# LayerNorm variances on ScalarE, loops written out and new instruction orders in a cross-attention and FFN kernel

## The chip, the core and the metric

The kernel runs on one core of a Trainium2 chip. The metric is the device time of one execution in microseconds (us). A core has five engines with a queue of instructions each: TensorE (PE, matmuls; PEld is its weight load), VectorE (DVE), ScalarE (ACT), GpSimd (POOL) and SyncE (SP), which issues the DMAs. Each takes its own queue strictly in order; between engines there are only semaphores.

## What is computed

For each of 16 batches of 256 rows and 512 columns (the reference, cut to its core):

```python
x = x + xattn(layernorm(x), ctx, ctx)      # per batch of 256 rows
x = x + ffn(layernorm(x), ...)
# xattn(q, k, v), dk = 512
scaled = einsum('bsd,bse->bde', q, k) / sqrt(dk)
attn = softmax(scaled, axis=1)
out = einsum('bde,bse->bsd', attn, v)
# ffn(x): weights of 4 bits, scales for each group of 128
gate_up = einsum('bsh,oh->bso', x, w_gu)           # 512 -> 2 * 1408
h = silu(gate) * up
y = einsum('bsi,hi->bsh', h, w_down)               # 1408 -> 512
return y / sqrt(mean(y * y) + 1e-6)
```

layernorm has no weights and an epsilon of 1e-5 under the root.

## The kernel before

**Tiling.** Two batches (b = 0, 1) make a macro of 512 rows; there are MACROS = 8. A row tile is 128 rows: J = 2 of them in a batch (index j), RT = 4 in a macro (rt). D = 512 is G = 4 groups of 128, the inner width of 1408 is T = 11 tiles (t). Values are split into a high part and the rest (`xn_hi`, `xn_lo`, `h_hi`, `h_lo` and so on), rounded for TensorE's fp32r, and `three_passes` (lines 336 to 338) multiplies high by high, low by high and high by low.

**Weights.** Once, in the prologue, `decode(c)` (five operations on VectorE, c = 0 to 2 gate and up, 3 to 5 down) turns the packed words into codes; `turn_weights(c)` multiplies them on TensorE by an identity or, for down, by `diag` (made by GpSimd's `diagonals`) into the four banks psD; ScalarE's `copy_weights(c, k)` and VectorE's `down_rest(c, k)` write the results out.

**Attention of batch b of macro a.** LayerNorm 1 is `ln1` on VectorE (bn_stats, memset, bn_aggr, then the variance times D plus epsilon, by a tensor_scalar on two columns, line 712), `rstd_1` on GpSimd (a power of minus one half) and `normalise1` on VectorE; `xn_high` on ScalarE and `xn_low` on GpSimd split the result, `ctx_high` and `ctx_low` the context. `scores(a, b, e)` for e = 0 to 3 go by turns into two banks (psA; psG for a = 0, b = 1); then `maximum` (VectorE), `exponent` (ScalarE, exp and its high part), `exp_low` (GpSimd). `turn_ctx` transposes the context, `ctxT_high` and `split_ctxT` evict it with 1/sum from `inverse_sums`. `mix(a, b, j, e)`, three matmuls each, make the output; `residual` adds x into x2_new. `ln2`, `rstd_2` and `normalise2` are the second LayerNorm, `turn_xn2` transposes all four row tiles, `xT_high` and `split_xT` evict.

**FFN of macro m.** `group_sum(m, t, n)`, two matmuls, n = 0 to 7, goes into psG[n % 2]: ScalarE's `scale_even` empties the bank of even n (line 1133), VectorE's `scale_odd` that of odd n (line 790), adding to the same part. A bank can be filled again only when it has been emptied. GpSimd's `add_parts` joins part_a and part_b (gate for k = 0, up for k = 1), ScalarE takes `tanh`, VectorE `silu` and `times_up`, then `h_high` (ScalarE) and `h_low` (GpSimd) split, and `down(m, t, rt)`, three matmuls, adds into psD[rt] over all t. At the end `squares`, `mean_squares`, `inverse_rms` and `finish` give the output rows, which SyncE stores.

**The order** is written out by hand, or rather call by call: each engine has a list `ffn(m, attend)` of its calls in one macro. The last downs of macro m - 1 and the whole attention of macro m + 1 are laced into the FFN of macro m. Macro 0 and macro 7 stand as straight code; macros 1 to 6 are a hardware loop (`Fori`) on every engine (SyncE's covers fewer), in which waits compare with registers. Ahead of it each engine has a list for the prologue, attention of macro 0 and the weights. SyncE loads x and ctx of the next macro as soon as their buffers are free (`next_loads`: x after the residual, ctx after the xn2 transposes).

## Time and profile before

| | us |
|---|---|
| median of 3 runs | 903.69 (901.34 to 904.29) |
| the profiled execution | 903.98 |
| its span, first to last instruction | 902.2 |
| before the first xn2 transposes | 87.08 |
| from there to those of macro 1 | 102.01 |
| to those of macro 7, six macros | 622.16 |
| from there to the end | 90.95 |

How to read it: the profile is one execution. The span is cut here at the transposes of xn2 (`turn_xn2`), the last work of each macro's preparation; they come once in a macro. TensorE is the busiest engine, with 828.8 us of 902.2. In a row of the timeline the brackets at the end tell how long the engine stood idle before this operation and what it waited for; "issue" means that the profile shows nothing it waited for.

### The profile page before, as it was taken

How to read it: one execution, taken by the hardware profiler on the slowest of the kernel's cores; microseconds unless marked ns; L12 is line 12 of the kernel's file. 1: busy time of each engine (PE TensorE's matmuls, PEld its weight loads, DVE VectorE, ACT ScalarE, POOL GpSimd, SP SyncE). 2: the span in 40 equal slices, each digit the busy share in tenths (PEclk: the TensorE clock that was granted, in tenths of full speed). 3: DMA queues.
4: the chain of work that ended last, by engine and by line, in shares of the span. 5: the costliest groups of instructions: out<-in, count | busy, mean ns of one | idle time of the engine just before them, and what ended most of it. 6: DMA issues, size and time to landing. Idle time of an engine off the chain costs nothing.

```text
span 902.2 us, 13380 instructions
## 1 busy us (share of the span) xinstructions
PE 828.8 (92%) x3625; PEld 633.6 (70%) x3625; DVE 670.1 (74%) x1081; ACT 533.9 (59%) x978; POOL 581.4 (64%) x456
## 2 busy tenths in 40 slices
PE   3476899999999999999999999999999999999996
PEld 2255588777777678767787677777787677876775
DVE  5366787688777787778867787777976787786664
ACT  2354675657564675647565675647665485646553
POOL 4353587657765677648756677648766488555655
PEclk9686999999999999999999999999999999999999
DMA  5000200021100120010200220020200211000201
GB/s 142 0 25 24 93 1 24 1 70 47 48 24 25 48 93 24 0 71 0 93 23 0 71 93 11 13 70 1 93 23 0 71 46 47 0 0 1 93 1 47
DMA packets 17660, 35.19 MB, mean 39 GB/s; under 512 B 3774, under 2 KB 4297, under 8 KB 16585
## 3 DMA queue, kind: packets, MB, share of 16 engines
q1 hardware_dynamic: 17609, 34.67, 10.7%
q14 instruction: 39, 0.32, 0.1%
q8 instruction: 12, 0.20, 0.1%
HBM read 17.89 MB, written 8.39 MB: 29 GB/s over the span
## 4 chain that ended last, share of the span: by engine, by line
PE 81%; DVE 7%; issue 5%; POOL 3%; ACT 2%; DMA 0%; DVEq 0%; ACTq 0%; POOLq 0%; SPq 0%
PE psG L408 19%; PE psG L409 17%; PE psD L338 8%; PE psD L336 8%; PE psD L337 8%; PE psA L336 6%; PE psA L338 6%; PE psA L337 6%; DVE bn L706 1%; DVE part_b L790 1%; DVE part_a L790 1%; PE psA L366 1%; PE psG L393 1%; POOL diag L1395 1%; POOL xn_lo L1348 1%
## 5 line engine op out<-in xcount | busy, mean ns | idle before, releaser
L1371 POOL TENSOR_TENSOR gate_up<-part_a,part_b 128x512 f32<-128x512 f32 x176 | 250.9, 1425 | 172.0 <-DVE part_b L790 155.1
L408 PE MATMUL psG<-xT_hi,gateupT 128*128 128x512 f32 x704 | 293.2, 417 | 24.8 <-DVE part_b L790 8.7
L409 PE MATMUL psG<-xT_lo,gateupT 128*128 128x512 f32 x704 | 279.5, 397 | 0.0
L408 PEld LDWEIGHTS psG<-xT_hi,gateupT 128*128 128x128 f32 x704 | 132.7, 189 | 107.5 <-DVE part_a L790 28.9
L1133 ACT ACTIVATE part_b<-psG,gu_scale 128x512 f32<-128x512 f32 x176 | 121.0, 687 | 129.3 <-PE psG L409 128.5
L790 DVE SCALAR_TENSOR_TENSOR part_a<-psG,gu_scale,part_a 128x512 f32<-128x512 f32 x176 | 131.3, 746 | 86.3 <-PE psG L409 75.7
L1133 ACT ACTIVATE part_a<-psG,gu_scale 128x512 f32<-128x512 f32 x176 | 121.1, 688 | 100.3 <-PE psG L409 88.0
L790 DVE SCALAR_TENSOR_TENSOR part_b<-psG,gu_scale,part_b 128x512 f32<-128x512 f32 x176 | 131.5, 747 | 63.6 <-PE psG L409 62.6
L1376 POOL TENSOR_TENSOR h_lo<-h,h_hi 128x512 fp32r<-128x512 f32 x88 | 114.0, 1295 | 59.1 <-ACT h_hi L1145 58.3
L409 PEld LDWEIGHTS psG<-xT_lo,gateupT 128*128 128x128 f32 x704 | 133.7, 190 | 18.7
L336 PE MATMUL psD<-down_hi,h_hi 128*128 128x512 f32 x352 | 140.8, 400 | 1.1 <-POOL h_lo L1376 1.1
L338 PE MATMUL psD<-down_lo,h_hi 128*128 128x512 f32 x352 | 139.7, 397 | 0.0
L337 PE MATMUL psD<-down_hi,h_lo 128*128 128x512 f32 x352 | 138.7, 394 | 0.0
L1360 POOL TENSOR_TENSOR exp_lo<-work,exp_hi 128x512 fp32r<-128x512 f32 x64 | 88.4, 1386 | 35.1 <-ACT exp_hi L1106 35.0
L1145 ACT ACTIVATE h_hi<-h 128x512 fp32r<-128x512 f32 x88 | 55.5, 630 | 49.7 <-DVE h L804 36.2
L804 DVE TENSOR_TENSOR h<-h,gate_up 128x512 f32<-128x512 f32 x88 | 80.5, 914 | 3.7 <-POOL gate_up L1371 1.2
L336 PEld LDWEIGHTS psD<-down_hi,h_hi 128*128 128x128 f32 x352 | 66.7, 189 | 16.7 <-POOL h_lo L1376 1.6
L338 PEld LDWEIGHTS psD<-down_lo,h_hi 128*128 128x128 f32 x352 | 66.4, 189 | 15.6
L337 PEld LDWEIGHTS psD<-down_hi,h_lo 128*128 128x128 f32 x352 | 66.5, 189 | 14.2
L798 DVE SCALAR_TENSOR_TENSOR h<-tanh_g,gate_up 128x512 f32<-128x512 f32 x88 | 74.0, 841 | 0.6 <-POOL h_lo L1376 0.2
L336 PE MATMUL psA<-xn_hi,ctx_hi 128*128 128x512 f32 x120 | 48.1, 400 | 15.7 <-POOL xn_lo L1348 15.3
L1101 ACT ACTIVATE work<-psA,neg_max 128x512 f32<-128x512 f32 x60 | 41.1, 685 | 29.6 <-DVE neg_max L732 29.0
(103 smaller groups left out, 1172.6 us busy)
## 6 DMA issues: line engine op xcount, KB each, us to landing
x_sb<-in_x_dram SPq DMA_DIRECT2D x16, 512.0 KB, 3.3
ctx_sb<-in_ctx_dram SPq DMA_DIRECT2D x16, 512.0 KB, 4.3
x_cur<-x_new SPq DMA_DIRECT2D x8, 1024.0 KB, 4.5
out_dram<-x_cur SPq DMA_DIRECT2D x7, 1024.0 KB, 4.2
out_dram<-x_cur SPq DMA_DIRECT2D x4, 256.0 KB, 2.0
gu_words<-_ffn_gate_up_packed_dram SPq DMA_DIRECT2D x1, 704.0 KB, 7.3
dn_words<-n_L_ffn_down_packed_dram SPq DMA_DIRECT2D x1, 352.0 KB, 5.2
gu_scale_rows<-_ffn_gate_up_scales_dram SPq DMA_DIRECT2D x1, 22.0 KB
```

Of the source, the lines that this page charges most:

```text
L336: nc.tensor.matmul(bank, s_hi, m_hi, start=first, stop=False)
L337: nc.tensor.matmul(bank, s_lo, m_hi, start=False, stop=False)
L338: return nc.tensor.matmul(bank, s_hi, m_lo, start=False, stop=last)
L408: nc.tensor.matmul(psG[n % 2][:, :], w, xT_hi[:, g, :], start=True, stop=False)
L409: nc.tensor.matmul(psG[n % 2][:, :], w, xT_lo[:, g, :], start=False, stop=True).then_inc(group_sums, 1)
L790: nc.vector.scalar_tensor_tensor(out=part, in0=psG[1][:, :], scalar=gu_scale[:, g, k, t:t + 1], in1=part, op0=ALU.mult, op1=ALU.add).then_ ...
L798: nc.vector.scalar_tensor_tensor(out=h[:, :], in0=tanh_g[:, :], scalar=1.0, in1=gate_up[:, 0, :], op0=ALU.add, op1=ALU.mult).then_inc(silu ...
L804: nc.vector.tensor_tensor(h[:, :], h[:, :], gate_up[:, 1, :], ALU.mult).then_inc(h_done, 1)
L1133: nc.scalar.activation(part, psG[0][:, :], ACT.Copy, scale=gu_scale[:, g, k, t:t + 1]).then_inc(even_scaled, 1)
L1360: nc.gpsimd.tensor_tensor(exp_lo[:, e, :], work[:, e % 2, :], exp_hi[:, e, :].bitcast(F32), ALU.subtract).then_inc(exp_lo_done, 1)
L1371: nc.gpsimd.tensor_tensor(gate_up[:, k, :], part_a[:, k, :], part_b[:, k, :], ALU.add).then_inc(gate_up_done, 1)
L1376: nc.gpsimd.tensor_tensor(h_lo[:, t % HBUF, :], h[:, :], h_hi[:, t % HBUF, :].bitcast(F32), ALU.subtract).then_inc(h_lo_done, 1)
```

## The change

Four things are changed together.

1. `ln1` and `ln2` end with bn_aggr. The memset and the tensor_scalar on VectorE are gone; ScalarE computes the same two columns with an ACTIVATE (`var_1`, `var_2`), four times a macro, at places of its own queue.
2. The loops over macros 1 to 6 are written out on all engines.
3. The prologue's lists have new orders on TensorE, VectorE, ScalarE and GpSimd. TensorE's wait for the identities moves into `turn_ctx`.
4. The macro's lists have new orders on these four engines. Which banks are used for what stays.

```diff
-            with sp.Fori(1, MACROS - 2) as m:
+            for m in range(1, MACROS - 2):
...
+                if is_first(a) and b == 0 and pair == 0:
+                    pe.wait_ge(ident_made, 4)
...
             def ffn(m, attend):
                 first = is_first(m)
+                if not first:
+                    down(m - 1, 9, 0)
                 group_sum(m, 0, 0)
                 group_sum(m, 0, 1)
                 if not first:
-                    down(m - 1, 9, 0)
+                    down(m - 1, 9, 1)
...
                 if not first:
-                    down(m - 1, 9, 3)
+                    down(m - 1, 10, 0)
                 group_sum(m, 1, 1)
                 group_sum(m, 1, 2)
-                if not first:
-                    down(m - 1, 10, 0)
                 group_sum(m, 1, 3)
                 group_sum(m, 1, 4)
...
                 group_sum(m, 2, 1)
                 group_sum(m, 2, 2)
+                group_sum(m, 2, 3)
                 if attend:
                     scores(m + 1, 0, 0)
-                group_sum(m, 2, 3)
+                    scores(m + 1, 0, 1)
                 group_sum(m, 2, 4)
...
                 group_sum(m, 10, 7)
-                down(m, 8, 2)
+                down(m, 8, 3)
                 if attend:
                     turn_xn2(m + 1)
-                down(m, 8, 3)
...
+            turn_weights(0)
             turn_ctx(0, 0, 0)
             turn_ctx(0, 0, 1)
+            mix(0, 0, 0, 0)
+            mix(0, 0, 0, 1)
+            turn_weights(1)
+            mix(0, 0, 0, 2)
+            mix(0, 0, 0, 3)
+            mix(0, 0, 1, 0)
+            mix(0, 0, 1, 1)
+            turn_weights(2)
+            mix(0, 0, 1, 2)
             scores(0, 1, 0)
             scores(0, 1, 1)
-            turn_weights(0)
...
-            with pe.Fori(1, MACROS - 1) as m:
+            for m in range(1, MACROS - 1):
                 ffn(m, True)
...
-                nc.vector.memset(var, 0.0)
                 for j in range(J):
                     nc.vector.bn_aggr(mean_var[:, j, :], stats[:, j, :]).then_inc(aggr_sem, 1)
-                dve.wait_ge(aggr_sem, q * J + J)
-                nc.vector.tensor_scalar(var, mean_var[:, :, 1], LN_EPS, scale, ALU.add, ALU.mult).then_inc(var_sem, 1)
...
+            def var_1(a, b):
+
+                q = a * 2 + b
+                act.wait_ge(ln1_aggr, q * J + J)
+                nc.scalar.activation(var1[:, J * b:J * b + J], mv1[:, J * b:J * b + J, 1], ACT.Copy, bias=D * LN_EPS,
+                                     scale=float(D)).then_inc(ln1_var, 1)
```

What the new orders move is seen best where the queues are laid out. The numbers after a tile's name are its buffers.

VectorE at the very start, before (after the statistics of x_sb0): the normalised rows of the first batch, two small copies, decode(0), then the statistics of the second batch:

```order
L710 BN_AGGR mv1<-bn 128x2 x2
L712 TENSOR_SCALAR var1<-mv1 128x2
L725 TENSOR_SCALAR work<-x_sb0,mv1,rstd1 128x512 x2
L828 COPY nibble_ident<-ident16 128x128
L830 COPY gu_scale_mixed<-gu_scale_rows 88x128
L844 TENSOR_SCALAR gu_raised<-gu_words 128x512
L846 TENSOR_SCALAR gu_magnitudes<-gu_words 128x512
L848 TENSOR_SCALAR gu_magnitudes<-gu_words 128x512
L851 SCALAR_TENSOR_TENSOR gu_codes<-gu_raised,gu_magnitudes 128x2x256
L855 SCALAR_TENSOR_TENSOR gu_codes<-gu_words,gu_magnitudes 128x2x256
L706 BN_STATS bn<-x_sb1 128x6 x2
```

The same place in the changed kernel:

```order
L711 BN_STATS bn<-x_sb0 128x6 x2
L714 BN_AGGR mv1<-bn 128x2 x2
L711 BN_STATS bn<-x_sb1 128x6 x2
L714 BN_AGGR mv1<-bn 128x2 x2
L727 TENSOR_SCALAR work<-x_sb0,mv1,rstd1 128x512
L829 COPY nibble_ident<-ident16 128x128
L831 COPY gu_scale_mixed<-gu_scale_rows 88x128
L727 TENSOR_SCALAR work<-x_sb0,mv1,rstd1 128x512
L845 TENSOR_SCALAR gu_raised<-gu_words 128x512
L847 TENSOR_SCALAR gu_magnitudes<-gu_words 128x512
```

The statistics of x_sb1 stand ahead of the first normalised rows, and decode(0) is followed by decode(1) at once.

VectorE near the end of the prologue, before: the second batch's residuals, ln2 and normalise2, and only then the first down_lo (`down_rest`), which empty the psD banks:

```order
L760 TENSOR_TENSOR x2_new<-psG0,x_sb1 128x512
L760 TENSOR_TENSOR x2_new<-psG1,x_sb1 128x512
L706 BN_STATS bn<-x2_new 128x6 x2
L708 MEMSET var2 128x2
L710 BN_AGGR mv2<-bn 128x2 x2
L712 TENSOR_SCALAR var2<-mv2 128x2
L774 TENSOR_SCALAR ctx_sb1<-x2_new,mv2,rstd2 128x512 x2
L865 SCALAR_TENSOR_TENSOR down_lo<-psD2,down_hi 128x512
```

In the changed kernel, from the split of the second batch's context on:

```order
L753 SCALAR_TENSOR_TENSOR ctxT_lo<-psG1,inv_sum,ctxT_hi 128x256 x2
L866 SCALAR_TENSOR_TENSOR down_lo<-psD2,down_hi 128x512
L866 SCALAR_TENSOR_TENSOR down_lo<-psD3,down_hi 128x512
L866 SCALAR_TENSOR_TENSOR down_lo<-psD0,down_hi 128x512
L866 SCALAR_TENSOR_TENSOR down_lo<-psD1,down_hi 128x512
L762 TENSOR_TENSOR x2_new<-psG0,x_sb1 128x512
L845 TENSOR_SCALAR dn_raised<-dn_words 128x192
```

Four down_lo stand ahead of the second batch's residual, and decode(5) has moved behind it.

VectorE in a macro around `ln1(m + 1, 1)`, at t = 3 and 4, before:

```order
L804 TENSOR_TENSOR h<-h,gate_up 128x512
L738 RECIPROCAL inv_sum<-exp_sum 128x4
L790 SCALAR_TENSOR_TENSOR part_a<-psG1,gu_scale,part_a 128x512
L706 BN_STATS bn<-x_sb1 128x6 x2
L708 MEMSET var1 128x2
L710 BN_AGGR mv1<-bn 128x2 x2
L712 TENSOR_SCALAR var1<-mv1 128x2
L790 SCALAR_TENSOR_TENSOR part_b<-psG1,gu_scale,part_b 128x512
```

And in the changed kernel:

```order
L805 TENSOR_TENSOR h<-h,gate_up 128x512
L740 RECIPROCAL inv_sum<-exp_sum 128x4
L791 SCALAR_TENSOR_TENSOR part_b<-psG1,gu_scale,part_b 128x512
L711 BN_STATS bn<-x_sb1 128x6 x2
L714 BN_AGGR mv1<-bn 128x2 x2
L791 SCALAR_TENSOR_TENSOR part_a<-psG1,gu_scale,part_a 128x512
```

The tensor_scalar between the aggregates and the next scaling is gone, and the statistics stand one scaling later.

## Rows read from the trace of the kernel before

**Rows 1.** The page's first part: busy time, share of the span, instructions.

```profile
PE 828.8 (92%) x3625; PEld 633.6 (70%) x3625; DVE 670.1 (74%) x1081; ACT 533.9 (59%) x978; POOL 581.4 (64%) x456
```

**Rows 2.** Table by stages: from:to, length, busy by engine, PEclk, DMA share, GB/s.

```profile
0.00:87.08 87.08, 44.73 (x237) 32.60 (x238) 45.56 (x94) 34.26 (x70) 39.11 (x41) 0.82 0.17 50
87.08:189.09 102.01, 97.82 (x425) 75.32 (x424) 79.08 (x129) 63.72 (x114) 66.51 (x51) 0.97 0.09 32
...
291.70:811.25 519.55, 503.98 (x2183) 386.48 (x2182) 406.64 (x646) 321.24 (x590) 353.59 (x270) 0.99 0.10 39
```

**Rows 3.** Timeline at the seams: start, duration, engine, line, operation, [idle before].

```profile
296.36 0.69 ACT L1133 ACTIVATE part_a<-psG,gu_scale 128x512 f32<-128x512 f32 x1 [1.98 <-issue]
...
297.18 0.49 PE L408 MATMUL psG<-xT_hi,gateupT 128*128 128x512 f32 x1 [1.20 <-ACT part_a L1133]
...
608.70 0.50 PE L408 MATMUL psG<-xT_hi,gateupT 128*128 128x512 f32 x1 [1.46 <-ACT part_a L1133]
...
712.71 0.49 PE L408 MATMUL psG<-xT_hi,gateupT 128*128 128x512 f32 x1 [1.97 <-ACT part_a L1133]
...
814.38 0.69 ACT L1133 ACTIVATE part_a<-psG,gu_scale 128x512 f32<-128x512 f32 x1 [0.46 <-PE psG L409]
```

**Rows 4.** Table by stages: a stretch of macro 0, straight code.

```profile
110.00:190.00 80.00, 79.97 (x357) 63.82 (x356) 61.41 (x100) 49.22 (x89) 55.51 (x43) 1.00 0.04 14
```

**Rows 5.** Timeline at the two ln1 of a looped macro.

```profile
404.52 0.74 DVE L712 TENSOR_SCALAR var<-mv 128x2 f32<-128x2 f32 x1
...
405.97 0.50 PE L408 MATMUL psG<-xT_hi,gateupT 128*128 128x512 f32 x1 [0.80 <-DVE part_a L790]
...
433.63 1.28 POOL L1360 TENSOR_TENSOR exp_lo<-work,exp_hi 128x512 fp32r<-128x512 f32 x1
...
433.80 1.15 DVE L712 TENSOR_SCALAR var<-mv 128x2 f32<-128x2 f32 x1
...
435.65 0.50 PE L408 MATMUL psG<-xT_hi,gateupT 128*128 128x512 f32 x1 [0.86 <-DVE part_b L790]
```

**Rows 6.** Timeline of TensorE in macro 7, group sums with nothing between.

```profile
829.23 0.50 PE L408 MATMUL psG<-xT_hi,gateupT 128*128 128x512 f32 x1 [0.37 <-DVE part_a L790]
...
830.81 0.51 PE L408 MATMUL psG<-xT_hi,gateupT 128*128 128x512 f32 x1 [0.38 <-DVE part_b L790]
```

**Rows 7.** Timeline of the first 16 us; one line of the x_sb loads.

```profile
6.68 0.40 SPq L277 DMA_DIRECT2D x_sb<-in_x_dram  x1
DMA to landing us min/median/max: 3.5/3.7/3.8
8.52 1.94 DVE L725 TENSOR_SCALAR work<-x_sb,mv,rstd 128x512 f32<-128x512 f32 x2 [2.43 <-POOL rstd L1336]
10.74 3.32 POOL L1348 TENSOR_TENSOR xn_lo<-work,xn_hi 128x512 fp32r<-128x512 f32 x1 [1.02 <-ACT xn_hi L1082]
12.26 0.68 DVE L855 SCALAR_TENSOR_TENSOR gu_codes<-gu_words,gu_magnitudes 128x512 uint32<-128x512 uint32 x1
15.34 0.80 PE L336 MATMUL psA<-xn_hi,ctx_hi 128*128 128x512 f32 x1 [15.34 <-POOL xn_lo L1348]
```

**Rows 8.** Timeline of the rest of the prologue.

```profile
18.31 0.69 DVE L732 TENSOR_REDUCE neg_max<-psA 128x1 f32<-128x512 f32 x1 [3.00 <-PE psA L338]
...
30.37 1.66 DVE L751 SCALAR_TENSOR_TENSOR ctxT_lo<-psA,inv_sum,ctxT_hi 128x256 fp32r<-128x256 f32 x4 [1.32 <-ACT ctxT_hi L1118]
...
43.35 4.03 ACT L1161 ACTIVATE gateupT<-psD 128x512 fp32r<-128x512 f32 x8 [9.63 <-PE psD L447]
...
48.73 0.69 DVE L760 TENSOR_TENSOR x_new<-psA,x_sb 128x512 f32<-128x512 f32 x1 [15.79 <-PE psA L338]
...
55.76 4.75 POOL L1395 TENSOR_TENSOR diag<-ident,dn_scale 128x512 f16<-128x512 f16 x4
...
79.63 1.29 DVE L706 BATCH_NORM_STATS2 bn<-x_new 128x6 f32<-128x512 f32 x2
...
84.98 2.31 PE L460 MATMUL psD<-diag,dn_codes 128*128 128x128 f16 x16 [5.20 <-DVE down_lo L865]
```

450 lines of the change are left out of this document (233 added, 217 removed).

## The prediction

> **What bounds the kernel now.** I read the engines' shares first. TensorE (PE) is busy for 92% of the span, no other engine above 74% [rows 1], and after the prologue it ran at 0.97 to 0.99 of its full 2.4 GHz [rows 2]. So there only time in which TensorE stands still can be won. The table by stages, cut at the first transposes of each macro's xn2, shows where it stands still [rows 2]: 42.4 us of the 87.08 before the first macro (at a granted clock of 0.82, a mix of both levels), 4.2 us of macro 0's 102.0, and 15.6 us in the 519.55 of five looped ones. Second I followed the chain and the timeline at TensorE's idle places in one macro. There are three kinds, and the change touches all: the seam between two passes of the loop [rows 3], two places where VectorE (DVE) computes a variance [rows 5], and runs of group sums that wait for one of the two psG banks [rows 6]. Last I read the prologue engine by engine [rows 7, 8].
>
> **Loops written out.** At a seam ScalarE stands 1.98 us in "issue", waiting for no semaphore, before the first scaling of the new pass. TensorE has only two banks for group sums, so it stops: 1.20 us. Three of the five seams are like this one (1.20, 1.23, 1.20), the others cost 1.46 and 1.97: 7.06 us in all [rows 3]. At the boundary to macro 7, where no loop jumps back, ScalarE waits 0.46 us for TensorE itself, so nothing is late next there. I take 7.0 off, with 6 and 8.5 as ends (a stop also costs the restart). What replaces the loops is straight code, two and a half times as long as the whole old program. The stretch from 110 to 190 us is straight code already, and TensorE was busy for 79.97 of its 80 us [rows 4], so I charge nothing for it.
> The Trainium skill ("Runtime: NRT & Kernel Launch", Instruction fetch mechanics) says that sequential code is fetched ahead and that a taken branch out of the fetched window stalls; the five seams and the quiet stretch agree. Another of its pages ("Advanced Engine Details and Errata", Control Flow Timing) gives a compare-and-branch some 0.1 us; by that the seams would be worth 0.5 us and the sum 6.5 us later. The trace's 1.98 decides.
>
> **Variances to ScalarE.** VectorE loses a memset and a tensor_scalar on two columns. The memset is hidden beside the aggregate. The tensor_scalar is not as small as its data: at 433.80 it took 1.15 us, because GpSimd (POOL) had begun exp_lo at 433.63 and the two did not run side by side; the scaling behind it came late, and TensorE stood 0.86 us [rows 5]. At 404.52 it took 0.74 us, TensorE stood 0.80 us, and with the scaling 0.66 us earlier 0.14 remain. Together 1.52 us in each of the seven macros that prepare attention: 10.6 us. Both LN2 variances sit where TensorE has other work and give nothing. The new operation on ScalarE is queued ahead of a scaling four times a macro. ScalarE is busy for 62% of these stages [rows 2] and reads neither the shared memory path of the other two nor a bank; no row shows a two-column activation there, so its price lies between nothing and the 0.69 us of a full one [rows 3]. I take 0.3 us of TensorE per macro (nearer to nothing, for two columns), 2.1 in all: -8.5, with ends -10.6 and -5.
>
> **New order in the macro.** Nothing is added, but work that filled gaps is moved. Four group sums, (1,1) to (1,4), now follow each other where down(10,0) stood between them, and so do (2,1) to (2,3) where the first scores stood. Group sums in a run pay for the banks: from 829.23 to 830.81 two sums take 1.58 us, while four matmuls at the usual spacing of 0.23 take 0.93: 0.65 lost [rows 6]. Two such places a macro in the six macros that have a predecessor are 7.8 us. Against that the downs moved away fill other gaps, and the scaling (1,5) is taken ahead of normalise1. The ends are -2 and +12; I take +5, two thirds of the visible price. In exchange VectorE's pile of maxima, finishes and silu at t = 2 and 3 is spread, one finish to each scaling; whoever waits there is TensorE at the odd bank. The last macro has no attention, its only shift is down(8,3), one trio ahead of the transposes: -0.5.
> SyncE's queue keeps its order of loads, copies and stores; the ctx loads still follow the xn2 transposes.
>
> **Prologue.** Here I followed the new queues step by step with the old durations.
> Start: ln1(0,1) now stands before normalise1(0,0,0), and x_sb1 lands 3.8 us after its issue at 6.68, so at 10.5; two statistics and their aggregates, 1.6 us, make it 12.1 where normalise1 began at 8.52. Then the first xn_lo: it was asked for at 10.74 and took 3.32 us where such an operation takes 1.28 [rows 5, 7]: it waited 2.0 us, until VectorE's last operation of decode(0) ended at 12.94. Now decode(0) and decode(1), which have 2.2 us of VectorE each, run in a row from 13.4 to 17.9, and two xn_lo bring the first scores to 20.4, 5.1 later than 15.34 [rows 7].
> What the change gains comes later. Before, decode(1) and decode(2) stood between the maxima; now decode(2), (3) and the scales do, so the 5.1 us stay until the first ctxT_lo is whole: 32.0 becomes 37.1 [rows 8]. There the old program made TensorE wait for the second half's scores and VectorE sit 15.79 us before the first residual, with everything behind it in the queue [rows 8]. Now mixes alternate with weights. Two rounds of weights (14 copies on ScalarE at 4.03/8 = 0.50 us, 7.0) and two more ScalarE operations, with six mixes of 0.7 us between, carry to 47.7. Two scores of the second half take 3.0 (one took as long at the low pace, 15.34 to 18.31 [rows 7, 8]); maxima, exponents, high and low parts of four blocks, transposes and the split take another 9.0, so mix(0,1,0,0) begins at 59.7. GpSimd's two sets of four diagonals (4.75 us each [rows 8]) fit at 36 to 41 and 46.6 to 51 and make the second exp_lo wait for nothing.
> End: eight mixes (5.6 us at the spacing of 0.23) and two rounds of short weight matmuls, 8.2 us with part of them at the low clock, to 67.9. Before, turn_weights(4) stood 5.20 us for a down_lo that was queued behind both normalise2 [rows 8]; now four of them stand ahead. After the last mix come ln2 (1.6 with its aggregates) and five full-size operations of VectorE, residual, two down_lo and two normalise2, at 0.69 [rows 8]: transposes of xn2 at 72.9. For handoffs I add 0.7: 73.6 against 87.08, -13.5. The ends are -18 (GpSimd not held up, below) and -6 (half of my steps 1 us late).
>
> **Sum** against the profiled execution's 903.98 us (span 902.2 and 1.8 around it; it lies 0.3 above the median of the runs, 903.69): 903.98 - 13.5 - 7.0 - 8.5 + 5.0 - 0.5 = 879.5 us.
>
> **Rivals.**
> (a) GpSimd gets in between two instructions of VectorE. Row 433.63 shows taking turns, one instruction against one [rows 5]; the xn_lo of 3.32 us speaks against [rows 7]. Then the two xn_lo wait one short instruction each, the scores begin at 16.9, 3.5 earlier: 876.
> The Trainium skill ("SBUF — State Buffer", SBUF: two separate sides) says that the pair of ports is held for one whole instruction and the other engine blocks; by that rule this rival would win, since five instructions are five chances. The trace has both.
> (b) The prologue's delay at the start is kept and the later gain is mostly eaten: low clock after a longer first wait, softmax of the second half in series with GpSimd. For it: every step there has a handoff, and the granted clock of this stage averaged 0.82 [rows 2]. It gives 4 instead of 13.5: 889.
> (c) The runs of sums cost the double, also at t = 2 and 3 behind the four finishes: +10 more, so 890. Against it: each finish is 0.7 us and now has a scaling of its own.
> (d) All gaps close well, the moved downs pay for themselves: order 0, prologue -18, so 868 to 870.
> (e) Slower than before: straight code has waits of its own. If an engine ran into code not yet there, each time would cost what a seam costs, 1.41 on average. The gain is eaten at 18 stops, three in each of the six macros; with four in each it is 913. Macro 0 and 7 are straight and show none [rows 4].
>
> **Chances.** Forecast 0.50, (a) 0.15, (b) 0.15, (c) 0.08, (d) 0.08, (e) 0.04. The range 866 to 893 holds (a) to (d) and the inner part of the forecast's own bounds; outside stay (e) and the cases where two terms go to the same end together, some 0.15. Within 0.3% (2.7 us, about what can be told from no change) 0.02, slower 0.04, faster 0.94.
>
> **What the new profile would show.** Seams: no "issue" before part_a, TensorE idle under 0.3 us. Variances: the scaling follows the aggregates directly, TensorE idle under 0.3 us behind ln1(m+1,1). Order: idle of 0.4 us at the third of the sums (1,1) to (1,4). Prologue: first scores at 20.4 (16.9 by (a)), first mix at 37, first transposes of xn2 at 73.6. Period from macro to macro 103.9 before (519.55/5), 102.2 after. Wrong would be: a period above 103.5, transposes after 80, or "issue" of a microsecond inside a macro.

## The result, and the profile after

| | us | ratio to before |
|---|---|---|
| before, median of 4 runs beside it | 903.99 (901.34 to 904.37) | |
| changed kernel, median of 4 runs | 861.75 (860.36 to 863.31) | 0.9539 [0.9514, 0.9564] |
| its profiled execution | 862.1, span 860.3 | |

The change takes off 42 us; I had forecast 24.5 and a range down to 866. The page of the changed kernel, busy time and share of the span:

```profile
PE 811.7 (94%) x3625; PEld 636.1 (74%) x3625; DVE 617.3 (72%) x1017; ACT 535.7 (62%) x1010; POOL 586.2 (68%) x456
```

TensorE still sets the time and does the same 3625 matmuls; its busy time fell by 17 us against [rows 1], part of it with the prologue's granted clock (0.94, it was 0.82: 44.7 to 40.8 us), the larger part (604.2 to 591.8) in the six macros, where 118 matmuls before and 61 after are drawn 0.45 us or longer (one that follows a stop 0.50, the usual one 0.39), and where two stretches at 1.2 instead of 2.4 GHz are gone (below). VectorE's busy time fell by 53 us. Only 19 of them are the 64 instructions that left it (16.9 the tensor_scalars, 1.9 the memsets); most of the rest are instructions that are still there and stood less beside GpSimd, silu at 63.4 for 74.0 us and normalise1 at 20.4 for 31.8. The table by stages, cut as in [rows 2] at the transposes of xn2, to 0.2 us (from:to, length, busy of PE, PEld, DVE, ACT and POOL, clock, DMA share, GB/s); the third row holds six macros:

```profile
0.00:71.25 71.25, 40.82 (x250) 30.48 (x250) 39.01 (x90) 36.99 (x78) 40.11 (x41) 0.94 0.20 60
71.25:171.69 100.44, 97.00 (x413) 75.29 (x414) 72.07 (x117) 62.11 (x113) 67.45 (x51) 0.98 0.09 32
171.69:768.37 596.68, 591.80 (x2618) 468.47 (x2618) 448.40 (x727) 386.38 (x732) 426.90 (x324) 1.00 0.11 41
768.37:860.30 91.93, 82.03 (x348) 61.83 (x348) 57.81 (x86) 50.22 (x87) 51.76 (x40) 0.99 0.09 35
```

So: prologue -15.8, macro 0 -1.6, the six macros -25.5 (622.16 to 596.68; 99.4 each, where I had forecast 102.2), the last +1.0. Nearly all that came unforeseen lies in the six macros. Of macro 0's 1.6 some 1.2 need not be the change's: in the profile of before the granted clock was 0.83 from 100 to 110 us, and the kernel with only its loops out, whose macro 0 has the same lists, had 1.00 there and took 100.7 us for it instead of 101.9.

The boundary of a macro, ScalarE's first scaling (start, duration, line, operation, [idle before]). In [rows 3] it waited 1.98 us for nothing that the profile shows; here it waits for TensorE:

```profile
174.98 0.69 ACT L1152 ACTIVATE part_a<-psG,gu_scale 128x512 f32<-128x512 f32 x1 [0.46 <-PE psG L411]
```

TensorE's stops inside macro 3, all of them:

```profile
382.32 0.50 PE L410 MATMUL psG<-xT_hi,gateupT 128*128 128x512 f32 x1 [0.39 <-DVE part_a L791]
388.80 0.50 PE L410 MATMUL psG<-xT_hi,gateupT 128*128 128x512 f32 x1 [0.38 <-DVE part_a L791]
```

These two stand in each of macros 1 to 6. They are the third of the group sums (1,1) to (1,4) and the last of (2,1) to (2,3), the two places named in the prediction. From start to start they cost 0.54 each, and 0.11 at the next matmul: 0.65, the price of [rows 6]. Macro 7 has the first of them too, which the prediction left out, since the downs of macro 6 have moved there as well:

```profile
779.95 0.50 PE L410 MATMUL psG<-xT_hi,gateupT 128*128 128x512 f32 x1 [0.39 <-DVE part_a L791]
```

The prologue, VectorE's statistics of x_sb1, the first normalised row, the end of decode(1), GpSimd's two xn_lo, the first scores, the first mix, the first mix of the second half, the transposes of xn2:

```profile
10.25 1.29 DVE L711 BATCH_NORM_STATS2 bn<-x_sb 128x6 f32<-128x512 f32 x2 [4.59 <-DMA x_sb<-in_x_dram]
...
11.73 0.52 DVE L727 TENSOR_SCALAR work<-x_sb,mv,rstd 128x512 f32<-128x512 f32 x1
...
16.71 0.68 DVE L856 SCALAR_TENSOR_TENSOR gu_codes<-gu_words,gu_magnitudes 128x512 uint32<-128x512 uint32 x1
...
12.99 6.74 POOL L1380 TENSOR_TENSOR xn_lo<-work,xn_hi 128x512 fp32r<-128x512 f32 x2 [3.37 <-ACT xn_hi L1087]
...
19.79 0.80 PE L336 MATMUL psA<-xn_hi,ctx_hi 128*128 128x512 f32 x1 [6.69 <-POOL xn_lo L1380]
...
35.71 0.80 PE L336 MATMUL psA<-exp_hi,ctxT_hi 128*128 128x512 f32 x1 [2.53 <-DVE ctxT_lo L753]
...
58.43 0.50 PE L336 MATMUL psG<-exp_hi,ctxT_hi 128*128 128x512 f32 x1 [2.78 <-DVE ctxT_lo L753]
...
71.25 1.12 PE L395 MATMUL psG<-ident,ctx_sb 128*128 128x128 f32 x4 [0.90 <-DVE ctx_sb L775]
```

### The profile page after: what moved, and what is told of

Same layout as the page of the kernel before. It is cut to its first block, busy times and chain, and to the rows that moved or that the text cites. A ratio compares the mean times of both kernels' runs of the same rounds, so it can differ in the third digit from the quotient of the medians.

```text
span 860.3 us, 11571 instructions
## 1 busy us (share of the span) xinstructions
PE 811.7 (94%) x3625; PEld 636.1 (74%) x3625; DVE 617.3 (72%) x1017; ACT 535.7 (62%) x1010; POOL 586.2 (68%) x456
## 4 chain that ended last, share of the span: by engine, by line
PE 89%; DVE 5%; ACT 2%; POOL 1%; issue 1%; SPq 1%; DMA 0%; POOLq 0%; DVEq 0%; ACTq 0%
PE psG L410 19%; PE psG L411 18%; PE psD L338 9%; PE psD L336 9%; PE psD L337 9%; PE psA L336 7%; PE psA L337 6%; PE psA L338 6%; DVE part_a L791 2%; PE psA L368 1%; PE psG L395 1%; PE psA L395 1%; POOL xn_lo L1380 1%; DVE bn L711 1%; ACT gateupT L1180 1%
## 5 line engine op out<-in xcount | busy, mean ns | idle before, releaser
L410 PE MATMUL psG<-xT_hi,gateupT 128*128 128x512 f32 x704 | 283.9, 403 | 11.3 <-DVE part_a L791 8.7
L805 DVE TENSOR_TENSOR h<-h,gate_up 128x512 f32<-128x512 f32 x88 | 75.9, 862 | 3.0 <-POOL gate_up L1403 1.3
L799 DVE SCALAR_TENSOR_TENSOR h<-tanh_g,gate_up 128x512 f32<-128x512 f32 x88 | 63.4, 721 | 2.1 <-POOL h_lo L1408 2.1
L1380 POOL TENSOR_TENSOR xn_lo<-work,xn_hi 128x512 fp32r<-128x512 f32 x32 | 53.4, 1687 | 3.7 <-ACT xn_hi L1087 3.7
```

The source lines that it names most:

```text
L410: nc.tensor.matmul(psG[n % 2][:, :], w, xT_hi[:, g, :], start=True, stop=False)
L799: nc.vector.scalar_tensor_tensor(out=h[:, :], in0=tanh_g[:, :], scalar=1.0, in1=gate_up[:, 0, :], op0=ALU.add, op1=ALU.mult).then_inc(silu ...
L805: nc.vector.tensor_tensor(h[:, :], h[:, :], gate_up[:, 1, :], ALU.mult).then_inc(h_done, 1)
```

## The experiments

Ratios are against runs of the kernel before beside them on the same chip (medians of 904.0 for the changed kernel, then 902.7, 902.7, 905.5 and 902.3 us). Differences in us between two kernels are of their medians, or, from the kernel before, of the ratio on 902.7; where kernels of different chips are compared and the ratios give another number, both are given. "Period" is the time from the xn2 transposes of one macro to those of the next.

### One part at a time

**Loops out alone** (the kernel before, nothing else changed).

```diff
-            with pe.Fori(1, MACROS - 1) as m:
+            for m in range(1, MACROS - 1):
                 ffn(m, True)
```

The same on VectorE, ScalarE, GpSimd and SyncE.

> The kernel before with nothing but its loops written out. Both theories (T1: the macro's order gave what I had not seen; T2: the variances were worth more than I said) expect the five seams and no more: 7 to 8.5 us, so 895.5 to 897 beside 904, with TensorE's idle time before the third group sum of each macro under 0.3 us. If straight code also saves the register work before each wait, it is under 893.

Measured: 878.64 us, 0.9733 [0.971, 0.9756]. That is -24.0, under 893, where the expectation says that straight code saves more than the seams; and here is most of the surprise. Five macros of it, under the same five of the kernel before in [rows 2] (519.55):

```profile
288.21:785.67 497.46, 493.29 (x2181) 389.65 (x2181) 394.15 (x646) 321.17 (x590) 355.93 (x270) 1.00 0.11 41
```

A period of 99.5 against 103.9, a gain of 4.4 a macro, where TensorE's stop at a seam was 1.41 on average.

**Loops out and variances on ScalarE**, the old orders (the variances behind scalings (0,4), (4,0) and (10,4) and behind h_high(m,5) on ScalarE).

```diff
                 scale_even(m, 0, 4)
+                if attend:
+                    var_1(m + 1, 0)
...
-            with act.Fori(1, MACROS - 1) as m:
+            for m in range(1, MACROS - 1):
```

> Old orders, loops written out, and the variances on ScalarE (var_1 behind scale_even 0,4 and 4,0, var_2 behind h_high 5 and scale_even 10,4). T1: the variances give about the 8.5 us of my sum on top of the loops, 888 to 889, and VectorE's silu keeps its mean near 0.84 us. T2: they give 19, so about 878.

Measured: 873.71, 0.9676 [0.9654, 0.9698], so -4.9 for the variances, on the base of straight code: 0.8 in each of macros 1 to 6, nothing in macro 0 (100.67 and 100.65). Both of my figures for the total were missed by the loops' term. The period is 98.7 (493.58 / 5), and TensorE has no stop left in it.

**The changed kernel with the old prologue.** Against the changed kernel, on TensorE (the other three engines likewise, with the variances at places that suit):

```diff
+            for e in range(2):
+                scores(0, 0, e)
             turn_scales()
-            scores(0, 0, 0)
-            scores(0, 0, 1)
-            scores(0, 0, 2)
-            scores(0, 0, 3)
-            turn_weights(0)
+            for e in range(2, 4):
+                scores(0, 0, e)
...
```

> The changed kernel with the old prologue's lists on all four engines (variances on ScalarE there too). Both theories: the first xn2 transposes come at 87 again instead of 71.25 and the time is 861.8 + 15.8 = 877.5; the macros' period stays 99.4. If part of the prologue's gain was taken back or given again by macro 0 (loads, clock), the difference of the times is off from 15.8 by that.

Measured: 879.58, 0.9741 [0.9718, 0.9763]. Against the changed kernel the prologue is worth 17.8; against the run before, which differs from it only in the macro's order, that order costs 5.9. In the two profiles it is 6.8: 4.0 in macros 1 to 6, 1.5 in the last macro, 0.7 in macro 0 and 0.6 in the prologue. The 877.5 was nearly hit.

**The changed kernel with the variances back on VectorE.**

```diff
+                nc.vector.memset(var, 0.0)
                 for j in range(J):
                     nc.vector.bn_aggr(mean_var[:, j, :], stats[:, j, :]).then_inc(aggr_sem, 1)
+                dve.wait_ge(aggr_sem, q * J + J)
+                nc.vector.tensor_scalar(var, mean_var[:, :, 1], LN_EPS, scale, ALU.add, ALU.mult).then_inc(var_sem, 1)
```

> The changed kernel with the variances back on VectorE (memset and tensor_scalar), all orders new, loops out. T1: +8 to +10 us, about 871, as the order carries the larger part. T2: +19, about 881. If the new order hides the tensor_scalar, the loss is under 4 us.

Measured: 871.94, 0.966 [0.9634, 0.9685]: in the new order the variances are worth 10.2 (8.8 by the two profiles), about twice what they are worth in the old one. Period 100.6 (502.87 / 5) against 99.5, and macro 0 is 1.4 longer. Behind the first ln1 TensorE stands 0.78 us in each macro (at 383.52), where the changed kernel has no stop.

**The new prologue alone.** The lists ahead of ffn(0, True) are the changed kernel's, all below them is as before, loops and VectorE's variances too; on VectorE:

```diff
             ln1(0, 0)
+            ln1(0, 1)
             normalise1(0, 0, 0)
+            mix_orders()
             normalise1(0, 0, 1)
...
```

> The kernel before, loops and variances as they were, with the new prologue alone (its variances on VectorE). If the terms add up, what the changed kernel loses with the old prologue: 902.7 - 17.8 = 884.9, 0.980 of before; by my forecast -13.5: 889.2. With the variances on VectorE in the prologue 0.5 to 1 us less.

Measured: 887.05, 0.9824 [0.9806, 0.9841], -15.9 (15.2 by the medians). In its profile the first xn2 transposes come 13.2 sooner and macro 0 is 2.0 shorter; the six looped macros are 2.2 longer, and two of their seams are followed by a stretch at 1.2 GHz. So the prologue's term is its own: 15.9 without the rest, 17.8 with it.

**All but the new order of the macro**: ffn(m, attend) of every engine is the old list with the variances laced in. Against the changed kernel:

```diff
             def ffn(m, attend):
                 first = is_first(m)
-                if not first:
-                    down(m - 1, 9, 0)
                 group_sum(m, 0, 0)
                 group_sum(m, 0, 1)
                 if not first:
-                    down(m - 1, 9, 1)
+                    down(m - 1, 9, 0)
...
```

> All of the change but the new order in the macro: new prologue, loops out, variances on ScalarE, old order of the macro. If the terms add up: 873.7 (the same with the old prologue) - 17.8 (the prologue's worth beside the new order) = 855.9, with a period of 98.8 and first xn2 transposes at 71.2; faster than the changed kernel by 5.9. If the new order was made for the new prologue (macro 0 starts with other work in flight), macro 0 is worse by 1 to 3 us: 857 to 859.

Measured: 855.33, 0.948 [0.9455, 0.9506]. The terms add up, and this kernel is faster than the changed one by 6.4 us (5.3 by the ratios). Five of its macros, with TensorE busy for all but 0.23 us:

```profile
268.74:762.53 493.79, 493.56 (x2181) 389.72 (x2181) 394.09 (x606) 324.03 (x610) 355.59 (x270) 1.00 0.11 41
```

### What the loops cost besides the seams

TensorE's stops in the looped kernel and in the one with loops out differ at the seam and at three more places: in macro 3, the one that [rows 5] is from, 411.71 (0.51 idle), 432.34 (0.22) and 435.65 (0.86, in [rows 5]) are gone. They stand in macro 1 of the looped kernel too, at 204.22, 224.80 and 228.10, ahead of which no seam lies. The last two stand in all six looped macros, the first in macros 1 and 3 alone. Looking back from them, two operations of VectorE are long. The kernel before, VectorE and GpSimd at silu(m,0) of macro 1 and at times_up(m,2) of macro 3:

```profile
201.69 1.82 DVE L798 SCALAR_TENSOR_TENSOR h<-tanh_g,gate_up 128x512 f32<-128x512 f32 x1
...
201.67 1.29 POOL L1354 TENSOR_TENSOR ctx_lo<-ctx_sb,ctx_hi 128x512 fp32r<-128x512 f32 x1
...
429.73 1.82 DVE L804 TENSOR_TENSOR h<-h,gate_up 128x512 f32<-128x512 f32 x1
...
429.71 1.30 POOL L1371 TENSOR_TENSOR gate_up<-part_a,part_b 128x512 f32<-128x512 f32 x1 [0.80 <-DVE h L798]
```

With the loops out, the same two places:

```profile
201.18 0.68 DVE L798 SCALAR_TENSOR_TENSOR h<-tanh_g,gate_up 128x512 f32<-128x512 f32 x1
...
201.21 1.81 POOL L1354 TENSOR_TENSOR ctx_lo<-ctx_sb,ctx_hi 128x512 fp32r<-128x512 f32 x1
...
419.77 0.69 DVE L804 TENSOR_TENSOR h<-h,gate_up 128x512 f32<-128x512 f32 x1
422.70 0.19 DVE L712 TENSOR_SCALAR var<-mv 128x2 f32<-128x2 f32 x1
...
419.81 1.81 POOL L1371 TENSOR_TENSOR gate_up<-part_a,part_b 128x512 f32<-128x512 f32 x1 [1.08 <-DVE h L798]
```

Whoever starts 0.02 to 0.04 us earlier runs undisturbed; the other takes longer, VectorE by 1.1 us and GpSimd by 0.5, and a VectorE that is late there makes TensorE stop. Over all runs with the old order of the macro that agrees at times_up(m,2) without an exception: in GpSimd's loop, where no wait was added there, VectorE starts 0.02 to 0.03 us after GpSimd and loses each time, and in macros 0 and 7, which are straight code in the kernel before too, it starts 0.03 to 0.04 us ahead and takes 0.69 (121.55 and 839.59). At silu(m,0) the drawn starts don't decide at the narrowest: in macros 2 and 5 of the kernel before, VectorE is drawn 0.02 us behind and still takes 0.68. Macro 2:

```profile
305.72 0.68 DVE L798 SCALAR_TENSOR_TENSOR h<-tanh_g,gate_up 128x512 f32<-128x512 f32 x1
...
305.70 1.85 POOL L1354 TENSOR_TENSOR ctx_lo<-ctx_sb,ctx_hi 128x512 fp32r<-128x512 f32 x1
```

In macros 4 and 6 silu(m,0) takes 0.99. So in the profiled run of before silu(m,0) is lost in two macros of six, times_up(m,2) in all six.

The seams cost more than their stop, too. Behind the third and the fifth of the five the granted clock fell to 0.50, which is 1.2 GHz, for some 3.4 us (the low clock below). These stretches began at 506.4 and at 714.6, some 2 us after TensorE had stopped for 1.20 and 1.97 us. No such stretch lies in the six macros with the loops out:

```profile
714.70:718.00 3.30, 3.30 (x10) 2.53 (x9) 3.13 (x8) 0.69 (x2) 3.11 (x3) 0.50 0.00 0
```

With the second place lost, the variance of ln1 comes beside an exp_lo and takes 1.15 us [rows 5]; with it won, the same instruction takes 0.19 with the loops out (0.56 in the looped kernel with both waits, below). I called this the theory of two lost starts, against two rivals: the stops are an echo of the seam, or every wait against a register makes every handoff slower.

**Hinted loops.** The loops kept, with a hint for the closing branch (`hint_back_edge`); the same on TensorE, VectorE and GpSimd.

```diff
-            with act.Fori(1, MACROS - 1) as m:
+            with nc.Fori(1, MACROS - 1, engines=[act.engine], hint_back_edge=True) as m:
```

> The kernel before in loops, with a prefetch hint for each loop's closing branch on the four engines. If the hint works, the seams go (2.0 us from matmul to matmul each, of which 0.2 also stand in straight code: 1.8 x 5 = 9.0) and both lost races stay: 893.7. If the loss within the macro is only an echo of the seam, it goes too: 879 to 882. If the hint does nothing: 902.7.

Measured: 896.15, 0.992 [0.9895, 0.9944]. Its boundary and five of its macros:

```profile
292.87 0.69 ACT L1133 ACTIVATE part_a<-psG,gu_scale 128x512 f32<-128x512 f32 x1 [0.54 <-PE psG L409]
...
289.49:803.03 513.54, 501.43 (x2181) 383.87 (x2181) 408.81 (x646) 322.16 (x590) 352.56 (x270) 1.00 0.11 39
```

The seams are gone and the period is 102.7, 1.2 less than 103.9. A seam was worth more than that, since silu(m,0) is now lost in all six macros (1.83) and not in two. Held against a macro 1 with the same outcome at silu(m,0), 102.6 where it is lost and 101.9 where it is won (the run that guards it, below), the five looped macros of before are longer by 1.5, 1.5, 1.9, 1.6 and 2.9, together 9.3 us; the 1.9 and the 2.9 are the macros with the low clock. The other 3.2 us a macro stay, with both long operations. The echo falls. The last macro is 2.4 longer than in the profile of before (93.5 against 91.1). There VectorE stands nearly 2 us in "issue" before silu(7,5), and TensorE stops for it:

```profile
851.34 0.69 DVE L798 SCALAR_TENSOR_TENSOR h<-tanh_g,gate_up 128x512 f32<-128x512 f32 x1 [1.97 <-issue]
...
852.75 0.50 PE L408 MATMUL psG<-xT_hi,gateupT 128*128 128x512 f32 x1 [1.40 <-DVE part_b L790]
```

**Two macros a pass**, two seams instead of five, on all four engines.

```diff
-            with pe.Fori(1, MACROS - 1) as m:
+            with pe.Fori(1, MACROS - 1, 2) as m:
                 ffn(m, True)
+                ffn(m + 1, True)
```

> The kernel before in loops of two macros a pass (three passes), so two seams instead of five, and the same waits against registers in each macro. Seams alone: 3 x 1.8 = 5.4 us less, 897.3, stalls at silu(0) and times_up(3) in all six macros. If the losses within a macro echo the seam ahead of it, three macros lose theirs too: 888 to 890.

Measured: 901.72, 0.9985 [0.9974, 0.9997]. Missed on both sides: its seams cost 3.0 and 3.5 us each (periods 105.6 and 106.1 against 102.6 inside a pass). At the first TensorE itself stands in "issue"; at the second it waits 1.54 and 2.15 us for VectorE. Behind both the granted clock is at its lower level:

```profile
397.33 0.50 PE L408 MATMUL psG<-xT_hi,gateupT 128*128 128x512 f32 x1 [2.11 <-issue]
...
398.90:402.00 3.10, 3.10 (x8) 1.81 (x7) 1.67 (x3) 1.21 (x2) 0.25 (x1) 0.50 0.23 83
610.50:613.50 3.00, 3.00 (x9) 2.32 (x8) 2.92 (x8) 0.98 (x2) 2.52 (x2) 0.50 0.00 0
```

The longer pass has fewer and dearer seams. Three of the four macros without a seam ahead have the same 102.6, which is what the run was for; the fourth, where VectorE won at silu(m,0), has 102.0.

**GpSimd made to start second** at two places of the looped kernel.

```diff
                 if attend:
+                    pool.wait_ge(silu_done, m * T + 1)
                     ctx_low(m + 1, 0, 1)
...
+                pool.wait_ge(h_done, m * T + 4)
                 add_parts(m, 4, 0)
```

> The kernel before, still in loops, with two waits made stricter on GpSimd: ctx_low(m+1,0,1) waits until silu(m,0) has ended, and add_parts(m,4,0) until times_up(m,3) has. Theory R (a race): in the looped macro GpSimd starts 0.02 us ahead of silu at 201.69 and of times_up at 429.73, each then takes 1.82 us, and TensorE loses 0.67+0.11 at 204.22 and 0.38+0.11+1.00+0.11 at 224.80 and 228.10; in straight code (loops out only) VectorE starts 0.03 to 0.04 us ahead and both losses are absent. So 2.4 us in each of 6 macros: 902.7 - 14.3 = 888.4, while the seams stay. Theory H (every wait against a register makes every handoff slower): the two places gain under 3 us in all, 900. A third case: GpSimd's later start is paid back elsewhere, 895.

Measured: 902.41, 1.0007 [0.9988, 1.0026]. No gain. Part of it was an error of mine: the operation beside times_up(2) is add_parts(m,3,0), and I had guarded the next tile's; times_up took 1.81 at 220.35 as before. silu(0) did become short (0.68), its stop went, and macro 1 took 101.9 instead of 102.6. Over the six macros 620.4 against 622.2 is 1.8 us less: the profile of before had lost that start in two macros only, 0.7 us each, so there was little more to win. No stretch of the low clock lies in this run's six macros; three of its five seams are long ones (ScalarE 2.4 to 2.5 us in "issue"), and the macros behind a seam take 1.8 more than macro 1. The test was therefore made again without seams and with the right tile:

```diff
+                pool.wait_ge(h_done, m * T + 3)
                 add_parts(m, 3, 0)
```

> The hinted loops (896.2, period 102.7 from macro to macro, no seam) with two waits made stricter on GpSimd: ctx_low(m+1,0,1) waits for the end of silu(m,0), and add_parts(m,3,0) for the end of times_up(m,2), which is the operation that GpSimd stood beside at 220.35 in the run before (that run guarded add_parts(m,4,0), one tile too late, and only silu(0) became short, 0.7 us a macro). Theory R: the straight code's better period is nothing but these two lost races; both become short, the variance of ln1(m+1,1) meets no exp_lo, period 100.3, time 896.2 - 14.4 = 881.8. Theory H (something else in the looped body, every handoff a little): the period stays above 101.5, time above 889.

Measured: 884.41, 0.9772 [0.9745, 0.9798], which is 882.1 on a before of 902.7, where 881.8 was expected. VectorE and GpSimd at times_up(2), and five macros:

```profile
219.60 0.69 DVE L804 TENSOR_TENSOR h<-h,gate_up 128x512 f32<-128x512 f32 x1
...
220.51 1.30 POOL L1371 TENSOR_TENSOR gate_up<-part_a,part_b 128x512 f32<-128x512 f32 x1 [1.74 <-DVE h L804]
...
287.20:788.62 501.42, 497.20 (x2182) 384.51 (x2181) 396.52 (x646) 322.30 (x590) 350.02 (x270) 1.00 0.11 40
```

Period 100.3, by two added waits, in a kernel that is still in loops and compares with registers everywhere. GpSimd waits longer and everything is faster.

**Which engine's loop tips the start?** The kernel before with the loop written out on one or two engines; first on VectorE alone.

```diff
-            with dve.Fori(1, MACROS - 1) as m:
+            for m in range(1, MACROS - 1):
                 ffn(m, True)
```

> The kernel before with the loop written out on VectorE alone; TensorE, ScalarE and GpSimd keep theirs. If it is VectorE's own handling of a register wait that makes it late by the hundredths of a microsecond that decide who starts first, silu(0) and times_up(2) take 0.68 again, the loss within a macro falls by 2.4 us and the seams (ScalarE's) stay: 888.4. If GpSimd's side decides it, or both: 900 to 902.7, with both operations at 1.8 us.

Measured: 904.22, 0.9979 [0.9967, 0.9992]. VectorE alone wins the start at silu(0), and not the one at times_up(2), which stays at 1.82 us (at 220.91):

```profile
201.24 0.68 DVE L798 SCALAR_TENSOR_TENSOR h<-tanh_g,gate_up 128x512 f32<-128x512 f32 x1
...
201.27 1.80 POOL L1354 TENSOR_TENSOR ctx_lo<-ctx_sb,ctx_hi 128x512 fp32r<-128x512 f32 x1
```

Neither of the two expected numbers stood for a single win. Macro 1 takes 101.9 as in the run that guarded silu(0) alone, and the six macros are 620.4 us against 622.2. That is again about what two starts are worth: in the other four macros the kernel before had not lost it either. Two of this run's seams are followed by the low clock (from 297.4 and 505.6), and these two macros took 104.3 and 104.8 where the other three behind a seam took 102.9 to 103.4.

The same edit on GpSimd alone:

```diff
-            with pool.Fori(1, MACROS - 1) as m:
+            for m in range(1, MACROS - 1):
```

> The kernel before with the loop written out on GpSimd alone. VectorE alone (the run before) won the start at silu(0) (201.24 against 201.27) and not the one at times_up(2). If GpSimd's register handling decides the second, which both engines enter when silu ends: times_up(2) takes 0.68, silu(0) 1.8, 1.6 us less in each of six macros: 0.9893 of before, 893. If the second needs both engines written out: 1.0 of before.

Measured: 893.10, 0.9893 [0.9876, 0.9909], the forecast ratio to the digit, which is partly luck: times_up(2) is short in all six macros and macro 1 is 1.7 shorter, but silu(0) took 1.83 in macros 1, 2 and 4 and 0.89 to 0.99 in the others, and three of the five seams are followed by the low clock. GpSimd alone tips times_up(2):

```profile
222.55 0.69 DVE L804 TENSOR_TENSOR h<-h,gate_up 128x512 f32<-128x512 f32 x1
...
222.59 1.80 POOL L1371 TENSOR_TENSOR gate_up<-part_a,part_b 128x512 f32<-128x512 f32 x1 [0.84 <-DVE h L798]
```

Both edits together:

> Loops written out on VectorE and GpSimd; TensorE and ScalarE keep theirs, and with them the seams. If these two engines' waits decide both races, both operations take 0.68, no second variance of 1.1 us, 2.4 us less in each of six macros less: 902.7 - 14.3 = 888.4, 0.984 of before, and the rest to 878.6 is the seams and the waits of TensorE and ScalarE. If ScalarE or TensorE tips one: 893 to 902.

Measured: 887.20, 0.9853 [0.9817, 0.9889] (expected 0.984): both operations are short, macro 1 takes 100.2, the others 101.2 to 101.7 with their seams, none of which is followed by the low clock.

### The order of the macro, and the start

**Two moves taken back** in the changed kernel.

```diff
                 if not first:
-                    down(m - 1, 10, 0)
                 group_sum(m, 1, 1)
                 group_sum(m, 1, 2)
+                if not first:
+                    down(m - 1, 10, 0)
...
+                if attend:
+                    scores(m + 1, 0, 0)
                 group_sum(m, 2, 3)
                 if attend:
-                    scores(m + 1, 0, 0)
                     scores(m + 1, 0, 1)
```

> The changed kernel with two moves of the new order taken back on TensorE: down(m-1,10,0) between the group sums (1,2) and (1,3), the first scores between (2,2) and (2,3). The two runs of group sums cost 0.54+0.11 each in six macros (the second in seven): 8.4 us by the stalls; since the whole new order costs 6.4 (861.8 against 855.3), the rest of it must gain: 861.8 - 6.4 to 8.4 = 853.4 to 855.4. If the stalls only move to another odd bank: 859 to 861.8.

Measured: 868.22, 0.9583 [0.9556, 0.9609], slower than the changed kernel (0.9539) by 4.0 us by the ratios, by 6.5 by the medians and by 6.3 in the two profiles. Worse than both expectations. TensorE's stops in the same macro:

```profile
382.39 0.50 PE L410 MATMUL psG<-xT_hi,gateupT 128*128 128x512 f32 x1 [0.38 <-DVE part_b L792]
...
390.60 0.50 PE L336 MATMUL psA<-xn_hi,ctx_hi 128*128 128x512 f32 x1 [0.49 <-POOL xn_lo L1381]
```

The first stop only moved to another bank, and the scores, one group sum earlier, now wait for the xn_lo that GpSimd has queued where the new order wants it. Five macros take 501.09 us against 497.27. Each engine's new order is made for the others' new orders; the price read at one stop isn't what taking the move back is worth.

**The statistics of x_sb1 behind decode(0)**, in the fastest kernel so far (new prologue, old order of the macro).

```diff
             ln1(0, 0)
-            ln1(0, 1)
             normalise1(0, 0, 0)
             mix_orders()
             normalise1(0, 0, 1)
             decode(0)
+            ln1(0, 1)
             decode(1)
```

> The fastest so far (new prologue, old macro order, 855.3) with the statistics of x_sb1 behind decode(0) instead of ahead of normalise1(0,0,0). The first xn_lo then waits only for decode(0) as in the kernel before, first scores at 15.3 instead of 20.2. If the whole later prologue hangs on the scores: 855.3 - 4.5 = 850.8. If something else is next late (copies of weights on ScalarE, diagonals on GpSimd, the granted clock): 853 to 855.3.

Measured: 851.82, 0.9404 [0.9386, 0.9421]; the kernel it is made from had 0.948 and 855.33. That is 6.9 us less by the ratios, but beside this run the looped kernel before was 2.8 us slower than beside the other; by the medians it is 3.5, in the two profiles 2.3, and 2.9 at the first xn2 transposes (70.40 and 67.53). So 850.8 was nearly reached. The first operation of decode(1), the two xn_lo, the first scores and the xn2 transposes:

```profile
14.47 1.24 DVE L849 TENSOR_SCALAR gu_raised<-gu_words 128x512 uint32<-128x512 uint32 x1
...
10.88 4.54 POOL L1381 TENSOR_TENSOR xn_lo<-work,xn_hi 128x512 fp32r<-128x512 f32 x2 [1.02 <-ACT xn_hi L1087]
...
15.48 0.80 PE L336 MATMUL psA<-xn_hi,ctx_hi 128*128 128x512 f32 x1 [4.48 <-POOL xn_lo L1381]
...
67.53 1.75 PE L395 MATMUL psG<-ident,ctx_sb 128*128 128x128 f32 x7 [1.11 <-DVE ctx_sb L779]
```

GpSimd's two xn_lo, asked for at 10.88, run once decode(0) has ended at 13.08, beside the statistics, and the first operation of decode(1) waits for the second of them. The first scores come 4.3 us sooner than in the changed kernel, the transposes 3.7 (2.9 sooner than in the kernel it is made from). This is the fastest kernel of the study.

## Why the prediction was wrong, step by step

The measured terms, as differences of medians on the way from the kernel before over loops out, variances and order to the prologue (together -40.8, forecast -24.5; the last step is against the changed kernel's runs on another chip):

| | forecast | measured |
|---|---|---|
| loops out | -7.0 (-8.5 to -6) | -24.0 |
| variances | -8.5 (-10.6 to -5) | -4.9 in the old order, -10.2 in the new |
| order of the macro | +5.0 (-2 to +12), last macro -0.5 | +5.9 with the last macro's +1.5 (+6.4 beside the new prologue) |
| prologue | -13.5 (-18 to -6) | -17.8 (-15.9 alone) |

**Loops.** This is the step that failed. What was wrong is the sentence that took the seams' stops for all that a loop costs, 7.0 us, and charged the straight code nothing either way. Measured it was 24.0. In the profiles the six macros are 24.8 shorter, and this is where they go: some 9.3 are the five seams, itself above my upper end of 8.5, since two of them are followed by a stretch of the low clock. About 9.6 are times_up(m,2), which VectorE loses to GpSimd in each of the six looped macros and wins in straight code. 1.4 are silu(m,0), lost in two. The other 4.4 (0.7 a macro, between the hinted kernel with both waits and the loops written out) were not taken apart. The plainest view of the same is without seams: a macro is 3.2 us shorter in straight code than in the hinted loop (99.5 against 102.7), and two waits on GpSimd give back 2.4 of them. The first test of the reading was at hand: macro 1 has no seam ahead of it and took 102.6, and inside the looped macro there were stops that none of my three kinds explained (411.71, 432.34). And times_up(m,2) itself took 0.69 in macros 0 and 7 and 1.8 in the six between. I had summed what the change names, and not asked where the 3.1 us of idle a macro [rows 2] all were.

The Trainium skill's page "Runtime: NRT & Kernel Launch" (Instruction fetch mechanics) has the seam right, a stall at a taken branch out of the fetched window: with the hint for that branch the 1.98 us of "issue" were gone. "Advanced Engine Details and Errata" (Control Flow Timing) gives some 0.1 us for a compare-and-branch, which no seam here shows. That a loop would move a start by hundredths of a microsecond stands on neither.

**Variances.** The operation on ScalarE takes 0.20 us, near to nothing, as taken. One of the two stops on which I priced the term was not the variance's: the 0.86 us behind the 1.15 us tensor_scalar [rows 5] came from times_up(2) having lost its start 4 us earlier. With that start won the same tensor_scalar took 0.19 and no stop followed. So in the old order only the first ln1 pays, 0.8 us in each of macros 1 to 6, and not in macro 0, which I had counted: 4.8 of the 4.9. Even in the kernel before the stop behind it is not in every macro: it is missing in 4 and 6, those with the low clock. What the move is worth alone in the looped kernel was not tried.

**Order.** Right in sign and place, and near in size: two stops of 0.65 a macro where they were forecast, 7.8 us in macros 1 to 6, of which 4.0 to 4.3 remain there. The rest of the 5.9 to 6.4 is outside: the last macro, forecast at -0.5, got longer by 1.5 (0.8 beside the new prologue). It has the first stop too, and its wait for the last h_lo grew from 1.12 to 1.82 us. That the total came out near +5.0 is thus in part luck. What the prediction also missed is that the price can't be taken back by undoing those two moves: that made it 4 to 6.5 us slower.

**Prologue.** The steps came as forecast: normalise1 at 11.7 (12.1), scores at 19.8 (20.4), first mix at 35.7 (37.1), the second half's scores at 46.7 (47.7) and its first mix at 58.4 (59.7), transposes at 71.3 (73.6). Of the missing 2.3 us 0.6 are there at the first scores, and it has grown to 1.4 at the first mix: from the scores to the ctxT_lo I had let the whole 5.1 us stay. The 47.7 doesn't follow from the parts it names, 37.1 + 7.0 + six mixes of 0.7 being 48.3 without the two ScalarE operations, so that it lies near is no proof of that step. The rest is in the last part, where I had added 0.7 for handoffs. Beyond the stage, macro 0 gained 1.6. I had counted 1.2 there with the variances, which gave nothing there in the old order and 1.4 in the new; some 1.2 are the low clock of the profile of before, and the rest is what the new prologue gives and the new order costs there.

**Rivals.** (a), GpSimd between two instructions of VectorE, fell: its two xn_lo were asked for at 12.99 and were not through until 19.73, after ten operations of two decodes in a row had ended at 17.39. The Trainium skill ("SBUF — State Buffer", SBUF: two separate sides) says that whichever engine starts first gets the shared port pair for the whole instruction and the other blocks. The trace agrees at the two starts, 1.82 us for an operation of 0.68 behind one of 1.3, but for the few silu(m,0) that are drawn 0.02 us behind and run undisturbed; but in a row of VectorE's operations without a gap the xn_lo waited for all ten. (b), (c) and (e) fell: the prologue gained more than forecast, not less, the runs of sums cost 0.65 and not the double, and no "issue" stands inside a macro (the last macro alone was slower than forecast, +1.0 for -0.5). (d) came closest, with a full gain in the prologue, but for the wrong reason, and even it ended at 868. The forecast that the period would fall to 102.2 failed downwards (99.4); I had named as wrong only a period above 103.5. My chances left nothing for a term that was far too small.

## What to carry to other kernels

Before pricing a loop by its seams, compare a pass that has no seam ahead with the straight code, and put a name on every stop inside it. Where two engines that hold each other up are released at nearly the same time, look at who starts first and by how much, in every pass and not in one: at 0.02 to 0.04 us, as here, a loop or a seam ahead can turn it, and it is better settled by a wait that makes the less urgent engine come second (here two waits on GpSimd took 14.4 us off the hinted loops' six macros). And a stop found behind a long instruction belongs to whatever made it late, so follow it back before crediting it to the edit.

## What the runs showed of the hardware that I had not expected

- Whether an engine runs a loop or straight code shifts the start of an operation enough to decide which of VectorE and GpSimd goes first. Each engine's own loop decided one place: GpSimd's the one at times_up(2), in every pass, VectorE's the one at silu(0) where no seam lay ahead; behind a seam silu(0) went either way in the looped kernel. What in the loop does it, its waits against registers or another thing, no run shows.
- A loop pass of two macros had seams of 3.0 and 3.5 us, one of one macro 1.5 to 2.9 in the kernel before; at one of the longer ones TensorE stood 2.11 us in "issue" itself.
- A seam can be followed by the low clock: after stops of 1.20 and 1.97 us TensorE was granted 0.50 for some 3.4 us, after three of 1.20 to 1.46 it was not. What decides it, no run shows. A loss read behind one seam need not stand behind the next.
- The hint takes the seam away and leaves a last macro 2.4 us longer, 93.5 against 91.1. VectorE stands 1.97 us in "issue" in it (1.95 in the other hinted kernel), in straight code behind the loop, where the kernel before shows none; why is open.
- GpSimd got no turn in 4.4 us of VectorE's operations of the decode kind without a gap, but did get in while VectorE took statistics: in the fastest kernel both xn_lo went through from there on, and the next decode's first operation took 1.24 us instead of 0.41.
